# Attention scores in blocks of 16 tokens and two planes, with 32x64 and 64x32 TensorE tiles and a rearranged iteration

### Which function is being tuned?

```python
smask = (np.bitwise_and(i[:, None], i[None, :]) == 0)
for layer in range(6):
    q, k, v = heads(h @ wq + bq), heads(h @ wk + bk), heads(h @ wv + bv)
    scores = einsum('bhqd,bhkd->bhqk', q, k) * scale
    a = softmax(scores * smask, axis=-1)
    att = einsum('bhqk,bhkd->bhqd', a, v) @ wo + bo
    h = ln(h + att, g1, be1)
    h = ln(h + gelu(h @ w1 + b1) @ w2 + b2, g2, be2)
```

### What was edited?

Blocks are of 16 tokens (64 blocks). The top bit of the block index splits the pairs into three groups (key half, query half) = (0, 1), (0, 0), (1, 0), each with 32 key blocks and 8 units. Eight heads x 16 keys fill the 128 partitions, so the 16 heads take two planes, and a unit of 1024 columns is 512 columns of each plane: 3 x 2 x 16 x 3^5 = 23,328 columns in all. A score matmul has 32 rows and 64 columns of weights, a value matmul 64 rows and 32 columns; of the four tiles of a block, two share columns (scores) or rows (values). Views of any number of dimensions replace the cutting into pieces, so a block is one matmul for each tile. Maxima are taken for each plane, the shift for both planes at once where the view allows it; the third group's denominators are summed by VectorE in two alternating chains and the first two groups' by GpSimd. The row maxima of the first group (the only one of the upper query half) are finished while the other groups run. The products, reciprocals and spreading of the denominators move from the end of an iteration into the score stage of the next; the second half of the feed-forward moves behind the score units. Keys and values are loaded with 16 DMAs each an iteration instead of 32. TensorE's 22 middle iterations are written out rather than looped.

```diff
-LO = 8
-BITS = 7
+LO = 16
+BITS = 6
+LOWS = BLOCKS // 2
+SETS = ((0, 1), (0, 0), (1, 0))
+SIDES = 2
...
+        def runs(units, apart):
+            out = []
+            for u in units:
+                for g, low, col in UNITS[u]:
+                    dims, n = query_dims(low), block_cols(low)
+                    if apart or len(dims) > 2:
+                        out += [(u, low, (a,), u * UNIT + a * HALF + col, n, a * HALF, dims) for a in range(SIDES)]
+                    else:
+                        out.append((u, low, (0, 1), u * UNIT + col, n, 0, [[HALF, SIDES]] + dims))
+            return out
...
+        MAXP = runs(range(SUNITS), apart=True)
+        SHIFTP = runs(range(SUNITS), apart=False)
+        POOLP = runs(range(2 * SET_UNITS), apart=False)
+        DVEP = runs(range(2 * SET_UNITS, SUNITS), apart=True)
...
-        PE_SLOT = {1: ["project0"], 3: ["mean0"], 5: ["var0"], 9: ["up00"], 11: ["up01"], 12: ["down0"], 13: ["up10"],
-                   14: ["up11"]}
+        DEN_AFTER, SPREAD_AFTER = 3, 5
+        REC_AFTER, NORM_ATT_AFTER = 3, 5
+        PE_SLOT = {7: ["project0"], 9: ["mean0"], 11: ["var0"], 15: ["up00"], 17: ["up01"], 20: ["down0"]}
+        DVE_SLOT = {7: ["add_att"], 9: ["centre0"], 11: ["norm0"], 21: ["add_ffn0"]}
+        PE_LATE = ("up10", "up11", "down1")
...
 # score products
-                                for p in DIAGONAL:
-                                    last = mm(view_block(dst[p, c:c + n], rs), diag[p, KEYS_AT[jh], p, jr],
-                                              view_queries(k_t[p, :], rs),
-                                              start=True, stop=True)
+                        for r in range(4):
+                            rows, to = slice(32 * r, 32 * r + 32), slice(r % 2 * 64, r % 2 * 64 + 64)
+                            last = mm(flat_like(ring[to, u % 2, :], r // 2 * HALF + col, dims), kd[rows, :, j],
+                                      view(qry[rows, :], q * HALF, dims), start=True, stop=True)
...
+                        if u == DEN_AFTER:
+                            den_by_token(it - 1)
+                        if u == SPREAD_AFTER:
+                            spread(it - 1)
...
 # value products
-                                for p in DIAGONAL:
-                                    last = mm(view_queries(acc[p, :], rs), diag[p, VALS_AT[jh], p, jr],
-                                              view_block(score[p, col + off:col + off + n], rs),
+                        for t in range(4):
+                            rows, to = slice(t % 2 * 64, t % 2 * 64 + 64), slice(32 * t, 32 * t + 32)
+                            last = mm(view(acc[to, :], q * HALF, dims), vd[rows, t // 2, :, j],
+                                      flat_like(score[rows, :], u * UNIT + t // 2 * HALF + col, dims),
+                                      start=(j == 0), stop=((g, low) == LAST[q]), skip_group_check=True)
...
-            with pe.Fori(1, ITERS - 1) as it:
+            for it in range(1, ITERS - 1):
                 iteration(it)
```

More of the change, by code:

```diff
@@ L73, in placement @@
[L73 to L141, removed]
@@ L144, in view_queries @@
[L144 to L159, removed]
@@ L164, in product_order, with block_cols, merged @@
-def product_order(u):
-    blocks = sorted((p for p in PLACE if u * UNIT <= p[1] < (u + 1) * UNIT), key=lambda p: (p[0] >= BLOCKS // 2, -p[2]))
+LOWS = BLOCKS // 2
+SETS = ((0, 1), (0, 0), (1, 0))
+SIDES = 2
+SIDE_HEADS = HEADS // SIDES
+def block_cols(low):
+    return LO << (BITS - 1 - bin(low).count("1"))
+def merged(dims):
+    out = []
+    for stride, n in dims:
+        if out and out[-1][0] == stride * n:
+            out[-1] = [stride, out[-1][1] * n]
+        else:
+            out.append([stride, n])
+    return out
@@ new lines, in query_dims, with view, flat_like, packing @@
+def query_dims(low):
+    return merged([[LO << k, 2] for k in range(BITS - 2, -1, -1) if not low >> k & 1] + [[1, LO]])
+def view(ap, first, dims):
+    return bass.AP(ap.tensor, ap.offset + first, [list(ap.ap[0])] + [list(d) for d in dims])
+def flat_like(ap, first, dims):
+    out, stride = [], 1
+    for _, n in reversed(dims):
+        out.insert(0, [stride, n])
+        stride *= n
+    return view(ap, first, out)
+def packing():
+    total = sum(block_cols(j) for j in range(LOWS))
+    room = [HALF] * (total // HALF) + [total % HALF]
+    units = [[] for _ in room]
+    for j in sorted(range(LOWS), key=lambda j: (-block_cols(j), j)):
+        q = max(range(len(room)), key=lambda q: (room[q], -q))
+        units[q].append((j, (HALF if q < len(room) - 1 else total % HALF) - room[q]))
+        room[q] -= block_cols(j)
+    assert not any(room) and units[0] == [(0, 0)]
+    return units
@@ L168, in product_order, with mixed @@
+def mixed(unit):
+    blocks = sorted(unit, key=lambda p: -block_cols(p[0]))
     half = (len(blocks) + 1) // 2
@@ L170, in product_order @@
     return [p for q in range(half) for p in large[q:q + 1] + small[q:q + 1]]
[L173 to L176, removed]
+PACKED = packing()
+SET_UNITS = len(PACKED)
+UNITS = [[(g, low, col) for low, col in mixed(unit)] for g in range(len(SETS)) for unit in PACKED]
+SUNITS = len(UNITS)
+UNIT_COLS = [sum(block_cols(low) for _, low, _ in unit) for unit in UNITS]
+UNIT = SIDES * HALF
+LAST = {q: [(g, low) for unit in UNITS for g, low, _ in unit if SETS[g][1] == q][-1] for q in (0, 1)}
 def adaln_kernel(nc, x_t, pe_t, wa, wb, lnf, c_t, wmod, w_gate, we1, we3, we2,
@@ L355, in adaln_kernel @@
         PRE_LN, ITER_LN = 2 * BATCH, 4
-        KEYS_AT, VALS_AT = (1, 0), (2, 0)
+        M_STEPS, REC_STEPS = 4, 3
+        CHUNKS = HALF // 128
         TILE_COLS = [slice(c * 128, (c + 1) * 128) for c in range(SEQ // 128)]
         assert SUNITS % 2 == 0 and UNIT == SEQ
[L360 to L368, removed]
         def chain(engine, signal, start=0):
@@ L379, in chain @@
             return step
[L381 to L393, removed]
@@ new lines, in scores_of, with queries_of @@
+        def scores_of(run):
+            u, low, sides, first, n, _, dims = run
+            if len(sides) == 1:
+                return flat_like(score[:], first, dims)
+            inner = flat_like(score[:], first, dims[1:]).ap
+            return view(score[:], first, [[HALF, SIDES]] + [list(d) for d in inner[1:]])
+        def queries_of(ap, run):
+            return view(ap, run[5], run[6])
+        MAXP = runs(range(SUNITS), apart=True)
+        MAX_STEPS = len(MAXP)
+        SHIFTP = runs(range(SUNITS), apart=False)
@@ new lines, in load_attention @@
+            def load_attention(it):
+                sp.wait_ge(s_vev, ONE + it + 1)
+                sp.sem_inc(s_past, 1)
+                sp.dma_start(v_dram, vt).then_inc(s_vst, 16)
+                sp.wait_ge(s_kev, it + 1)
+                sp.sem_inc(s_past, 1)
+                sp.wait_ge(s_full, ONE + it * SUNITS)
+                for h in range(HEADS):
+                    p = slice(h * HD, (h + 1) * HD)
+                    sp.dma_start(kd[p, h % 4 * LO:(h % 4 + 1) * LO, :],
+                                 keys[p].rearrange("p (l j) -> p l j", l=LO)).then_inc(s_kx, 16)
+                sp.wait_ge(s_pv, ONE + it)
+                sp.sem_inc(s_past, 1)
+                sp.wait_ge(s_vst, it * 16 + 16)
+                for h in range(HEADS):
+                    row = h % SIDE_HEADS * LO
+                    sp.dma_start(vd[row:row + LO, h // SIDE_HEADS, h % 4 * HD:(h % 4 + 1) * HD, :],
+                                 v_dram[h * HD:(h + 1) * HD, :].rearrange("d (l j) -> l d j", l=LO))\
+                        .then_inc(s_vx, 16)
@@ L478, in _ @@
+            load_input(0)
+            sp.wait_ge(s_zero, 2)
+            load_attention(0)
+            with sp.Fori(0, ITERS - 1) as it:
+                sp.wait_ge(s_qev, it + 1)
+                load_input(it, ahead=1)
+                load_tail(it)
+                sp.wait_ge(s_vx, it * 256 + 256)
+                sp.sem_inc(s_past, 1)
+                load_attention(it + 1)
+            load_tail(ITERS - 1)
             sp.wait_ge(s_fin, ONE + 2 * ITERS - 1)
+            sp.wait_ge(s_den, ITERS * len(POOLP))
@@ L578, in spread, with den_by_token @@
             def spread(i):
-                pe.wait_ge(s_rec, i * 3 + 3)
+                pe.wait_ge(s_rec, i * REC_STEPS + REC_STEPS)
                 for cols in TILE_COLS:
-                    last = nc.tensor.transpose(red[:, cols], q_t[:, cols], ident[:])
+                    last = nc.tensor.transpose(acc[:, cols], e8[:, cols], ident[:])
                 last.then_inc(s_denb, 1)
+            def den_by_token(i):
+                pe.wait_ge(s_den, i * len(POOLP) + len(POOLP))
+                pe.wait_ge(s_dend, i * (len(DVEP) + 1) + len(DVEP) + 1)
+                pe.wait_ge(s_fin, ONE + i * 2 + 1)
+                for q in range(2):
+                    for c in range(CHUNKS):
+                        for a in range(SIDES):
```

(196 more changed lines are left out.)

384 lines of the change are left out of this document (161 added, 223 removed).

### What does the profiler show before the change?

One profiled execution on the slowest core, in us unless ns is written; L12 is line 12 of the kernel. 1 busy time (PEld: TensorE's weight loads), 2 busy tenths in 40 slices (PEclk: granted clock), 3 DMA queues, 4 the chain that ended last, 5 costly groups with the idle time before them and its releaser, 6 DMA issues.

```text
span 3628.4 us, 161866 instructions
## 1 busy us (share of the span) xinstructions
PE 3057.8 (84%) x67516; PEld 2011.5 (55%) x67516; DVE 2606.6 (72%) x9159; ACT 1679.1 (46%) x1969; POOL 1335.2 (37%) x2047
## 2 busy tenths in 40 slices
PE   4798888889889888888888888888988988975699
PEld 1656655655555565565565665565565566553233
DVE  3877777786786787786787777778678778754544
ACT  3445454454454464554454545445445445435222
POOL 3424434533533532542542443353353354230000
PEclk8899999998999999999899999999889999987899
DMA  2101101110100100110110110110010010020000
GB/s 78 27 18 39 29 18 38 37 30 18 39 28 19 40 27 19 38 30 17 38 29 17 39 35 13 36 38 29 18 39 28 19 40 29 18 77 12 3 9 12
DMA packets 91118, 105.93 MB, mean 29 GB/s; under 512 B 64880, under 2 KB 68208, under 8 KB 90400
## 3 DMA queue, kind: packets, MB, share of 16 engines
q1 hardware_dynamic: 86944, 82.95, 8.2%
q10 hardware_dynamic: 3456, 12.58, 0.9%
HBM read 53.53 MB, written 29.36 MB: 23 GB/s over the span
## 4 chain that ended last, share of the span: by engine, by line
PE 63%; DVE 16%; issue 11%; ACT 9%; DMA 1%; SPq 0%; DVEq 0%; ACTq 0%
PE acc L648 23%; PE ring L606 15%; PE acc L557 5%; DVE red L1026 5%; PE ring L574 4%; ACT score L847 3%; PE acc L563 3%; DVE score L1075 2%; PE acc L738 2%; PE ring L727 2%; PE ring L728 2%; DVE q_t L1026 1%; PE red L668 1%; DVE res L928 1%; PE ring L622 1%
## 5 line engine op out<-in xcount | busy, mean ns | idle before, releaser
L648 PE MATMUL acc<-score,diag 32*32 32x128 f32 (+6 forms) x37440 | 939.4, 254 | 199.3 <-issue 167.9
L648 PEld LDWEIGHTS acc<-score,diag 32*32 32x32 f32 x37440 | 817.0, 137 | 348.3 <-issue 313.6
L606 PE MATMUL ring<-k_t,diag 32*32 32x64 f32 (+5 forms) x26688 | 900.1, 288 | 117.4 <-ACT score L847 63.6
L1026 DVE TENSOR_TENSOR red<-red,score 128x32 f32<-128x32 f32 (+5 forms) x2520 | 759.8, 301 | 265.1 <-ACT score L847 204.1
L1264 POOL TENSOR_TENSOR q_t<-q_t,score 128x64 f32<-128x64 f32 (+4 forms) x1728 | 860.5, 498 | 135.5 <-POOL q_t L1264 0.2
L606 PEld LDWEIGHTS ring<-k_t,diag 32*32 32x32 f32 x26688 | 630.1, 136 | 452.3 <-issue 391.5
L847 ACT ACTIVATE score<-ring 128x1024 f32<-128x1024 f32 (+3 forms) x456 | 419.7, 937 | 564.3 <-PE ring L606 564.3
L1075 DVE TENSOR_TENSOR score<-red,score 128x64 f32<-128x64 f32 (+6 forms) x3312 | 655.0, 273 | 0.8
L865 ACT ACTIVATE score<-score 128x1024 f32<-128x1024 f32 (+3 forms) x456 | 420.1, 967 | 93.2 <-DVE score L1075 92.6
L1239 POOL TENSOR_TENSOR n_t<-n_t 128x512 f32<-128x512 f32 x240 | 293.9, 1224 | 455.9 <-DMA v_scratch<-n_t 438.9
L1093 DVE TENSOR_TENSOR red<-red,score 128x64 f32<-128x64 f32 (+5 forms) x1536 | 387.3, 252 | 57.0 <-ACT score L865 1.8
(11 more groups left out here) (186 smaller groups left out, 2674.8 us busy)
## 6 DMA issues: line engine op xcount, KB each, us to landing
wb_s<-in_wb SPq DMA_DIRECT2D x24, 581.0 KB, 5.6
h_in<-h_scratch SPq DMA_DIRECT2D x24, 512.0 KB, 5.5
diag<-gl SPq DMA_DIRECT2D x768, 16.0 KB
v_scratch<-n_t SPq DMA_DIRECT2D x24, 512.0 KB, 4.4
diag<-v_scratch SPq DMA_DIRECT2D x768, 16.0 KB
h_scratch<-att ACTq DMA_DIRECT2D x24, 512.0 KB, 6.2
wa_s<-in_wa SPq DMA_DIRECT2D x24, 193.5 KB, 5.8
score<-in_x_t SPq DMA_DIRECT2D x8, 512.0 KB, 6.1
```

Source lines behind the costliest of these rows:

```text
L606: last = mm(view_block(dst[p, c:c + n], rs), diag[p, KEYS_AT[jh], p, jr], view_queries(k_t[p, :], rs), start=True, stop=True)
L648: last = mm(view_queries(acc[p, :], rs), diag[p, VALS_AT[jh], p, jr], view_block(score[p, col + off:col + off + n], rs), start=(j == 0), s ...
L1026: V.tensor_tensor(r, r, s, ALU.max).then_inc(s_max, 1)
```

### What were the times without the change?

| what | value |
|---|---|
| median of 3 executions | 3631.6 us (3627.34 to 3641.57) |
| profiled execution, span | 3630.26 us, 3628.4 us |
| PE busy | 3057.8 us (84%) |
| DVE busy | 2606.6 us (72%) |
| ACT busy | 1679.1 us (46%) |
| POOL busy | 1335.2 us (37%) |
| granted TensorE clock, mean | 0.919 |
| chain that ended last, by engine | PE 63%, DVE 16%, issue 11%, ACT 9% |
| score products (L606), PE | 900.1 us |
| value products (L648), PE | 939.4 us |
| running maxima (L1026, into red and into q_t), DVE | 759.8 + 229.5 us |
| denominators on DVE (L1093) | 387.3 us |

### What was predicted before the run?

VectorE was to take over from TensorE as the limit: 108 us of work plus 10 us of waits give 118 to 119 us an iteration, 13 less, 24 x 13 = 312 us. Predicted 3320 us, 8 in 10 between 3200 and 3530.

### Did it help?

New time over old: 1.0759, so slower.

| | before | after |
|---|---|---|
| median | 3636.59 us (3627.34 to 3643.89, 4 runs) | 3909.9 us (3908.21 to 3920.92, 4 runs) |
| profiled execution, span | 3628.4 us | 3908.0 us |
| PE, DVE, ACT, POOL busy | 3057.8, 2606.6, 1679.1, 1335.2 us | 2946.0, 2755.7, 1931.0, 1544.6 us |
| granted TensorE clock | 0.919 | 0.845 |

The change made the kernel slower: ratio 1.0759, 95% interval 1.0725 to 1.0794. The forecast was 3320 us, faster. An iteration went from 131.6 us to 144.1 us.

The account below looks back on a forecast made before the run.

Parts of the forecast that it names:

- about 47 us and barely fit: GpSimd's denominator sums per iteration: growing by a third from 36 us to about 47, just fitting.
- the moving of the denominator products: Denominator products, reciprocals and spreading go into the next score stage, closing most of VectorE's 17 us gap.
- 10 us of waits: VectorE's waits for norms and transposes per iteration, added to its 108 us of work to give 118 to 119 us.
- 108 us of own work: VectorE per iteration: maxima 38 us, shift 33, denominators 13, everything else about 24.
- the 17 us between the last denominator step and the first maximum: VectorE's idle gap behind the value products (1635.14 to 1652.60), of which most was to close.
- The tiles that share rows or columns overlap as the diagonal ones did: TensorE's score stage: if four tiles still overlap, 1.0 to 1.1 us a unit of 512 columns, 24 units.
- TensorE's load fell: Score stage: TensorE's load falls despite 23,328 columns instead of 17,496, to 384 matmuls of 64 weight columns per pass.
- The written-out TensorE program helps a little: TensorE: less instruction traffic was to help a little; no size given.
- The side on which the kernel might end slower: TensorE tiles sharing rows or columns fail to overlap: up to 3.4 us a unit, near 4900 us; slower 0.10.
- 48 us more in each of two passes: Extra time per pass over now if tiles sharing rows or columns do not overlap, at up to 3.4 us a unit.

### Why was the prediction wrong, and where it was right?

**The main cause, shown: TensorE comes to the denominator products before GpSimd's sums are there.** The change moved these products from the end of an iteration into TensorE's program behind the fourth score unit of the next one, ahead of all later units. While TensorE waited there it made no score units, and ScalarE and VectorE ran dry: in the iteration read, TensorE waited 7.61 us for GpSimd (180.1 us in the whole execution), ScalarE 18.92 us for the next score unit, VectorE 14.38 us for the products. The sums were late because GpSimd had a multiplication ahead of them whose input came at 1567.1, where the first exponentials were ready at 1557.6. That order is older than the change; but before, the multiplication began 0.75 us behind the first shift of the scores, and after the change 15.4 us, since TensorE made its input only behind the last feed-forward products and two units of value products. With only that multiplication moved behind the first half of the sums the kernel took 3698.75 us instead of 3909.9: 211 of the 273 us of loss. With half of the sums left out and nothing moved it took 3693.92 us, no better: what cost was that the sums came late, and work taken from GpSimd beyond that brought nothing. The other 62 us, and the gain that did not come, lie behind the two terms below as far as runs priced them. Whether the denominator products would cost less a few units later no run shows.

**The step that failed: "about 47 us and barely fit".** The forecast had GpSimd's sums grow by a third from 36 us, a busy time divided by 24, and took the moving of the denominator products for a pure gain. The size was no error: by the same measure the sums came to 42.7 us (1024.3 over 24). But from first to last they took 43.4 us before and 52.4 us after, and the forecast never placed their start and the demand for them. The start went from 3.1 to 17.8 us behind the first shift; the demand came at 62.7 us behind it (1614.5 against 1551.85), and 17.8 + 52.4 is 70.2, which is the wait of 7.6 us.

**A term that was missing: the denominator products.** Nothing was put down for them on the path. Before, they were 8 matmuls of 16 columns an iteration and took 1.96 us at its end. Now they are 24 of 8 columns and took 10.4 us at a granted clock of 0.50, which is the lower of the two levels, 1.2 GHz; 8.2 us with the sums in time. Leaving three quarters of them out brought 129 us (3698.75 to 3570.01 us).

**The term of the sum that was too small: 10 us of waits.** The forecast made VectorE the limit, with 108 us of own work and 10 us of waits an iteration. Its own work was forecast right: 106.9 of 144.1 us. The waits were 37.2 us instead of 10; they had been 31.4 us before (131.6 less 100.2), and only the 17 us between the last denominator step and the first maximum had been named as going. So VectorE did not become the limit. Besides the 14.4 us, some 13 us stood in the score stage, where norm and feed-forward steps lie in TensorE's and ScalarE's programs between score units: a gelu or a logarithm there waits for its matmul (the gelu passes 279.0 us in the whole execution), and the score copies behind it wait too. With the multiplication moved and seven eighths of the first feed-forward half left out the time fell by another 164 us, to 3534.6 us, and VectorE's waits for score copies fell by 147 us. That is its products and passes as well as the waits on them, so it is a price of having them there, not a gain that is to be had whole. With three quarters of the denominator products left out as well it took 3413.2 us; the two gains add up (164 and 129 us against 286 us), so the two are separate costs. That time lies inside the range forecast, but the forecast counted the whole feed-forward, and here most of one half and of the denominator products is missing. So it is not shown that the expected gain could be had; the 93 us that still lack to 3320 us stay unassigned.

**What was right.** The tiles that share rows or columns overlap as the diagonal ones did: two score units in 2.19 us and two value units in 2.02 us, where one score unit of twice the columns took 2.17 us before. TensorE's load fell, from 900.1 to 789.1 us in score products and from 939.4 to 627.3 us in value products. The idle stretch of VectorE at the end of an iteration closed, from 17 us with little work to a wait of 0.96 us. The written-out TensorE program helps a little: with the loop back the kernel took 3926.49 us, 16.6 us more. The side on which the kernel might end slower was named as tiles failing to overlap; it was another. Its price does not come out of its own figures either: 48 us more in each of two passes, 24 times, are some 2300 us on top of 3632, near 5940 us and not 4900, unless half of it hides, which was not said.

**Where the time went, by stage of one iteration.** From the end of the attention sum to the last masked maximum 68.3 us became 79.1 us; the turn to the first shift 7.0 us became 5.8; from there to the attention sum 56.5 us became 59.2. The loss is in the score stage, the stage that the shorter units were to shorten.

### What carries over to other kernels?

When work moves between stages, put a start and a deadline beside each producer and consumer; a busy time that fits into the iteration says nothing about that. Look at what stands in an engine's program ahead of the first instruction that another engine needs: one multiplication whose input had become late stood ahead of sums that were ready to start, and moving it behind half of them gained 211 us here. And price the small steps in the slots of a stage, each by itself: a quarter of the denominator products and an eighth of one feed-forward half in their place took 129 and 164 us off.

### What was not expected of the hardware?

The granted clock fell from 1.00 to 0.51 in the middle of the denominator products with the sums in time, 2.25 us after their start, although by the records TensorE was busy throughout (2.25 of 2.25 us and 5.94 of 5.94 us); by their start times an instruction went from about 0.11 us to 0.21 us. 0.51 is the lower of the two levels, 1.2 GHz. Ahead of them TensorE had spent 6.46 us in score products at a granted clock of 0.58. Behind them the clock stayed low: the next 72 instructions of score products took 3.90 us at 0.50, and 2.65 us at 1.00 where only a quarter of the denominator products ran ahead of them (1.4 us at 1.00). So part of the price of these products lies behind them. The Trainium skill's TensorE: Matmul & The Clock Gate, part 1, says that the throttled state is the default and activity releases it. The rise to 1.00 behind the score products agrees; the fall, in products that kept TensorE's row in the profile busy, that sentence does not explain, and no run here shows its cause.
